# New order, engine split, first transfers and 38 instead of 53 warming pieces for a two-layer transformer on eight cores

## The chip, the cores and the metric

One Trainium2 chip, all eight cores. Each core runs the same program on its own data: core 2b + s computes 256 of the 512 tokens of batch element b, and for that the keys and values of all 512. No core waits for another. The metric is device time in microseconds (us) of the slowest core, from one launch.

The engines are called as the profile calls them: PE is TensorE (matmuls), DVE is VectorE, ACT is ScalarE, POOL is GpSimd, SP is SyncE, which here only starts transfers.

## The reference, cut to what matters

Two transformer layers of width 256 with 16 heads of 16, 4 x 512 tokens, in float32. Layer 0 is modulated by a vector `cond`, layer 1 by a small net on the same vector.

```
# layer 0
ada = silu(cond) @ ada_w.T + ada_b                 # g1, g2, s1, s2, sh1, sh2
h = ln(x) * (1 + s1) + sh1
q, k, v = split(h @ qkv_w.T + qkv_b);  q, k = rope(q), rope(k)
x = x + (softmax(q k^T / 4) v @ proj_w.T + proj_b) * g1
h2 = ln(x) * (1 + s2) + sh2
x = x + (gelu(h2 @ fc1_w.T + fc1_b) @ fc2_w.T + fc2_b) * g2
# layer 1
tp = swiglu(cond @ w_t1 + b_t1) @ w_t2 + b_t2      # shift1, scale1, shift2, scale2
h = rms(x) * g1 * (1 + scale1) + shift1
q, k, v = split(h @ w_qkv + b_qkv);  q, k = rope(q), rope(k)
x = x + softmax(q k^T / 4) v @ w_ao + b_ao
h = rms(x) * g2 * (1 + scale2) + shift2
x = x + swiglu(h @ w_fc + b_fc) @ w_fo + b_fo
```

## The kernel before, in words

The work is cut into 738 *pieces*: `(engine, kind, arguments)`. `natural_order` (line 258) lists them; a table `ORDER` (line 291) gives for each kind the places in the whole program at which its pieces stand, in turn; `program` (line 386) sorts by place. Each engine executes its own pieces strictly in that order (`whole_program`), and a piece waits by semaphores for what it needs, so a piece that waits holds up everything behind it on its engine. The places come from a planner, as numbers written into the file. A second pair of tables names the engine of the kinds that several engines can do: `USUALLY` (line 127) for the kind, `ELSEWHERE` (line 132) for single pieces. `LOADS` (line 122) is the order of the first transfers.

Arguments: `u` is the layer, `h` or `qh` the half of the tokens (0: the core's own 256, 1: the other 256), `op` 0 for Q and 1 for K, `n` one of 12 attention *steps*. A step is four heads of one half of the queries: steps 0 to 7 are layer 0 (both halves), steps 8 to 11 layer 1 (own half only). The pieces that matter here, with their line in the profile:

- `warm` (L735): one 128x512 matmul of zeros into a free bank. It computes nothing and keeps PE active. Before there are 53.
- Norm: `stats` (DVE, L1103 to L1116), `root` (POOL, L1697), `rows` (L1127 on DVE, L1442 on ACT), `turn` (PE transposes, L796), `modulate` (L1389 DVE, L1462 ACT); then `bias` adds the next bias row to x (L1308 DVE, L1707 POOL).
- Modulation vectors: `mod_0` (two vector products, L742), `lift`, `column` (L761); `gates` (four matmuls, L771; DVE L1055); the time net `net_1`, `net_2` (L742).
- Projections: `qk` (8 matmuls, L809), `take` (ACT L1474 or DVE: bias, out of PSUM), rope by `sine` (L1317), `cosine` (L1140, POOL L1657), `rotate` (L1148), `high` and `low` (rounded value and remainder; L1362, L1326, POOL L1725), `scatter` (32 matmuls, L839, into four banks), `place` (two pieces per scatter, ACT L1503 and L1506, DVE L1415 and L1418: into the K and Q tiles of heads). `v` (8 matmuls, L821), `take_v` (L1159).
- A step: four `peaks` (L857: Q K^T, tokens by keys), each followed by `reduce` (DVE, L1172: the largest score of each row); `top` (DVE L1191: transpose of the maxima) and `top_row` (SP: four transfers that put them into a spare row of Q), or for the first step of a layer `row` (PE L894) and `put`; four `scores` (L878: K Q^T with the maximum taken off), four `exp` (ACT, L1525), four `values` (L936); `lanes`, `inverse`, `output`, `back` (DVE or POOL: divide by the sum, turn); after two steps `project` (L948), after a half `residual` (L1273).
- In layer 1 keys come in two parts: steps 8 to 11 run first on the own half (reduce L1172 `half_top`, `half`, `hold`), and, when the other half has come through layer 0, on the second: then `factor` (PE L910), `rescale` (L1213) and `merge` join the two parts.
- MLP: `high_h`, `low_h`, four `up` (L975), `hidden` (ACT: GELU L1568 in layer 0, SiLU L1573 in layer 1), `gated` (layer 1), `high_a` and `low_a` (L1299, L1601; L1340, L1739), four `down` (L998). Its weights come in 20 chunks through two stage buffers: `load_w` (SP), `gate_w` (layer-0 down weights times the gate), `high_w` (L1373 DVE, L1585 ACT: rounded), `low_w` (L1353 DVE, L1752 POOL: remainder). A buffer is free for chunk c + 2 when `low_w` of chunk c is done.

PSUM: six banks in three pairs are a ring (`places`, line 443); a piece takes the banks whose readers come earliest in the program, and waits for those readers. A scatter takes two pairs, a peaks or scores piece one. The whole of layer 1's first weights (`w1`, 1 MB) lies over the weights of the time net, so its transfer waits for `net_2`.

The order is a plain list, for instance:

```
("sp", "load"): (5, 8, 9, 10, 22, 25, 26, 41, 44, 47, 54, 71, 86, 91, 93, 100, 124, 144, 265, 400),
("pe", "qk"): (39, 42, 63, 68, 419, 420, 503),
("any", "take"): (40, 43, 65, 79, 422, 425, 513),
```

## Time and profile before

| what | value |
|---|---|
| device time, three runs | 203.04, 203.01, 201.53 us; median 203.01 |
| profiled execution | 203.01 us |
| its span on the slowest core (core 5) | 201.2 us |
| spans of the cores | 199.9, 199.7, 199.4, 200.1, 199.1, 201.2, 198.8, 199.3 us |
| mean granted TensorE clock of the cores | 0.983, 0.991, 0.982, 0.991, 0.991, 0.981, 0.999, 0.989 |
| transferred | 13.29 MB |

The profile is of one execution, on its slowest core. The span runs from the first to the last instruction; the device time has some more around it. A busy share counts instructions from start to end; matmuls overlap each other, and their ends are modelled. The granted clock is a share of full speed: 0.50 is the lower of TensorE's two levels.

### The profile page before, as it was taken

Reading aid. Unit: us, or ns where it says so; the run is one execution under the profiler, and the core shown is the slowest. Engines: PE = TensorE matmul, PEld = TensorE weight load, DVE = VectorE, ACT = ScalarE, POOL = GpSimd, SP = SyncE. Lnnn points to the kernel's source line nnn. Section 1 sums busy time; section 2 is a strip of 40 time slices with the busy share of each in tenths; the row PEclk is TensorE's granted clock in tenths of the full one; section 3 lists DMA queues with packets and bytes.
Section 4 is the critical chain, followed back from the end, with each engine's and each line's share of the span. In section 5 each row is a group of like instructions: output and inputs, shape, how many; then the busy total and the mean of one; then the engine's idle time right before and its main releaser. Section 6 shows DMA issues by size and latency. Waiting matters only on the chain.

```text
span 201.2 us, 4226 instructions; the slowest of 8 cores (198.8 to 201.2 us)
## 1 busy us (share of the span) xinstructions
PE 174.9 (87%) x1559; PEld 121.4 (60%) x1559; DVE 148.0 (74%) x297; ACT 104.5 (52%) x151; POOL 60.8 (30%) x68
## 2 busy tenths in 40 slices
PE   7688889888989999999976999968799988969993
PEld 5466644454434454887745988745455544649993
DVE  3669957899989877955477299897969998662652
ACT  2015850446957758978215567135675479052440
POOL 0410075374542301393134630225213020220500
PEclk9999997999999999999999999999969999999999
DMA  5899143502035100001026000003101303000001
GB/s 135 146 259 330 69 119 96 179 1 56 1 106 209 57 4 0 0 4 52 5 41 272 0 3 0 0 4 106 41 18 54 96 11 108 0 3 0 0 3 52
DMA packets 6628, 13.29 MB, mean 66 GB/s; under 512 B 1488, under 2 KB 2000, under 8 KB 6352
## 3 DMA queue, kind: packets, MB, share of 16 engines
q1 hardware_dynamic: 6608, 13.02, 22.1%
q8 instruction: 13, 0.21, 0.4%
q14 instruction: 7, 0.06, 0.1%
HBM read 12.70 MB, written 0.26 MB: 64 GB/s over the span
## 4 chain that ended last, share of the span: by engine, by line
PE 51%; DVE 16%; issue 15%; ACT 7%; POOL 6%; DMA 2%; DVEq 0%; ACTq 0%; POOLq 0%
PE ring L975 9%; PE ps_o L936 8%; DVE top L1172 8%; PE ps_b L998 7%; PE ring L857 6%; PE ring L839 4%; PE ring L878 4%; ACT pr L1525 4%; PE ring L809 4%; DVE half_top L1172 2%; DMA xs<-in_x 2%; PE ring L821 2%; PE ring L771 2%; POOL rstd L1697 1%; POOL wl L1752 1%
## 5 line engine op out<-in xcount | busy, mean ns | idle before, releaser
L1525 ACT ACTIVATE pr<-ring 128x1024 f32<-128x1024 f32 x48 | 47.7, 1024 | 24.0 <-PE ring L878 21.7
L1172 DVE TENSOR_REDUCE top<-ring 128x2 fp32r<-128x1024 f32 (+1 forms) x48 | 48.0, 1040 | 7.2 <-PE ring L857 6.9
L1752 POOL TENSOR_TENSOR wl<-stage,wh 128x512 fp32r<-128x512 f32 x15 | 19.7, 1319 | 51.8 <-DVE wh L1373 42.2
L857 PE MATMUL ring<-kt,qt 64*128 64x512 f32 (+1 forms) x128 | 24.2, 410 | 5.8 <-DVE half_top L1172 2.0
L936 PE MATMUL ps_o<-pr,va 128*17 128x256 f32 x384 | 27.2, 387 | 1.0 <-ACT pr L1525 0.8
L878 PE MATMUL ring<-qt,kt 64*128 64x256 f32 x192 | 21.7, 318 | 1.9 <-ACT pr L1525 0.7
L857 PEld LDWEIGHTS ring<-kt,qt 64*128 64x128 f32 x128 | 11.3, 186 | 19.7 <-issue 5.2
L878 PEld LDWEIGHTS ring<-qt,kt 64*128 64x128 f32 x192 | 14.7, 190 | 11.9 <-issue 4.4
L735 PE MATMUL ring<-calm 128*128 128x512 f32 x53 | 19.2, 477 | 2.1 <-DVE calm L1021 1.5
L809 PE MATMUL ring<-hf,wf 128*128 128x256 f32 x56 | 13.1, 383 | 2.0 <-ACT hf L1462 1.3
L975 PE MATMUL ring<-hh,wh 128*128 128x256 f32 x64 | 13.4, 291 | 1.6 <-DVE hh L1281 1.6
L936 PEld LDWEIGHTS ps_o<-pr,va 128*17 128x17 f32 x384 | 8.4, 96 | 10.4 <-issue 5.6
L1697 POOL TENSOR_TENSOR rstd<-rstd,minus_half 128x2 f32<-128x2 f32 (+1 forms) x9 | 5.8, 651 | 28.8 <-DVE rstd L1110 18.4
L735 PEld LDWEIGHTS ring<-calm 128*128 128x128 f32 x53 | 10.9, 218 | 5.2 <-DVE calm L1021 1.5
L1474 ACT ACTIVATE raw<-ring,col 128x256 f32<-128x256 f32 x14 | 5.9, 471 | 14.6 <-PE ring L809 14.6
L809 PEld LDWEIGHTS ring<-hf,wf 128*128 128x128 f32 x56 | 10.3, 190 | 4.3 <-issue 1.9
L975 PE MATMUL ring<-hh,wl 128*128 128x256 f32 x64 | 12.7, 280 | 0.0
L998 PE MATMUL ps_b<-wl,act_h 128*128 128x256 f32 x48 | 12.5, 294 | 0.0
L1172 DVE TENSOR_REDUCE half_top<-ring 128x2 fp32r<-128x512 f32 x16 | 10.5, 686 | 2.5 <-PE ring L857 2.5
L998 PE MATMUL ps_b<-wh,act_h 128*128 128x256 f32 x48 | 11.9, 281 | 0.0
L975 PEld LDWEIGHTS ring<-hh,wh 128*128 128x128 f32 x64 | 9.9, 188 | 2.7 <-DVE hh L1281 2.1
L975 PEld LDWEIGHTS ring<-hh,wl 128*128 128x128 f32 x64 | 9.8, 188 | 0.0
(141 smaller groups left out, 311.3 us busy)
## 6 DMA issues: line engine op xcount, KB each, us to landing
...
wf<-in_w_t SPq DMA_DIRECT2D x1, 1024.0 KB, 5.7
wf<-in_w_f SPq DMA_DIRECT2D x1, 1024.0 KB, 5.8
...
qt<-top_t SPq DMA_DIRECT2D x40, 1.0 KB
...
```

The source lines that it names most:

```text
L735: nc.tensor.matmul(place("warm", i), calm[:, 0:P], calm[:, :], start=True, stop=True).then_inc(signal["pe", "warm"], 1)
L809: last = nc.tensor.matmul(bank[:, f * TH:(f + 1) * TH], w[:, k, c:c + P], hf[:, k, tokens(h)], start=(k == 0), stop=(k == KC - 1))
L839: last = nc.tensor.matmul(to, sel[rows, part, a, first:first + P], src[rows, slot, f, :], start=(n == 0), stop=(n == 3))
L857: last = nc.tensor.matmul(found[:, e, :], qt[rows, qh, g, a, t * P:(t + 1) * P], kt[rows, g, a, keys_of(u, c)], start=True, stop=True)
L878: last = nc.tensor.matmul(pair[:, e, s * TH:(s + 1) * TH], kt[rows, g, a, t * P:(t + 1) * P], qt[rows, qh, g, a, :], start=True, stop=True)
L936: last = nc.tensor.matmul(ps_o[32 * h:32 * h + HD + 1, n % 2, :], va[:, t, QUAD * g + h, :], pr[:, 2 * pr_pair(n, tp) + h // 2, h % 2, s, ...
L975: last = nc.tensor.matmul(dst, wp[:, k, c:c + P], hp[:, k, tokens(h)], start=(first and k == 0), stop=(hp is hl and k == KC - 1), skip_gro ...
L998: last = nc.tensor.matmul(ps_b[:, t * C:(t + 1) * C], ap[:, slot, s, t * P:(t + 1) * P], wp[:, f, :], start=(f == 0 and t == 0 and wp is w2l),
L1172: nc.vector.tensor_reduce(to.rearrange("p (e c) -> p e c", e=2)[:, :, a * TT + t], found_of(n, m, c), AX_X, ALU.max, negate=True).then_inc ...
L1525: nc.scalar.activation(pr[:, 2 * pr_pair(n, tp) + a].rearrange("p e s t -> p e (s t)"), pair_of("scores", n, m)[:, :, :], ACT.Exp, scale=SCALE
L1697: nc.gpsimd.tensor_tensor(rstd[:, s], rstd[:, s], minus_half[:, 0:TT if p == BOTH else 1], ALU.pow).then_inc(signal["pool", "root"], 1)
L1752: nc.gpsimd.tensor_tensor(wl[:, chunk_at(c)], stage[c % NSTAGE][:, :], wh[:, chunk_at(c)].bitcast(F32), ALU.subtract).then_inc(signal["poo ...
```

## The change

Two numbers and three tables of the program change; the code of the pieces stays.

`NWARM` goes from 53 to 38. `LOADS` has another order. `ELSEWHERE` puts some 60 pieces on another engine. `ORDER` gives nearly every piece a new place. There are 723 pieces now.

PE's order at four places, with `T1` for the turn of the other half's tokens in layer 0's first norm:

- Start, before: 14 warm, mod_0 0, column 0, turn, 2 warm, K, Q (own half), warm, T1, 2 warm, K (other), K scatter, warm, Q (other), Q scatter, 2 warm, K scatter (other), mod_0 1, warm, peaks. After: warm, mod_0 0, warm, column 0, turn, 3 warm, K, T1, Q, mod_0 1, K (other), K scatter, Q (other), Q scatter, v, K scatter (other), warm, net_1, column 1, peaks. From peaks 0 to peaks 4 there is one warm before, seven after.
- Between the layers, before: project, net_2, column 3, 4 warm, turn (layer 0), 3 warm, turn (layer 1), up, K, Q, up, up, up, K scatter, down, Q scatter, down, peaks. After: project, net_2, 5 warm, column 3, 3 warm, turn, warm, turn, K, Q, up, up, up, K scatter, up, Q scatter, down, peaks; the other three downs stand among the peaks of steps 8 to 10.
- Before the last turn: before 10 warm, after 7.
- Last MLP: before up, up, up, up, down, down, down, down. After up, up, down, up, up, down, down, down.

DVE's order at the start: after, take (K) is on DVE, the second of each pair of `place` for Q, for the other half's K and (later) the other half's Q is on DVE, and v's `take_v`, a `low_w` and `mod_0` 1 stand ahead of the first `reduce`. In layer 1, POOL has two of the four `rescale`. The GELU of the last `hidden` of layer 0's first half stands behind the last `exp` of layer 0 and not ahead of the last six.

The diff, cut to its core:

```diff
@@ -113,14 +113,14 @@
-NWARM = 53
+NWARM = 38
 STEPS = [(u, qh, g) for u in range(LAYERS) for qh in query_halves(u) for g in range(NQ)]
 TURNED = [n for n, step in enumerate(STEPS) if step == (step[0], 0, 0)]
 MLPS = [(u, h, fp) for u in range(LAYERS) for h in query_halves(u) for fp in range(PAIRS)]
-LOADS = ("x0", "cond", "ada0", "col", "eye", "k0", "x1", "q0", "trig0", "trig1", "proj0", "ada1", "ada2",
-         "row_v", "v0", "grow", "t1", "row", "t2", "w1")
+LOADS = ("x0", "cond", "ada0", "col", "eye", "k0", "x1", "trig0", "q0", "ada1", "v0", "trig1", "ada2", "t1",
+         "row_v", "proj0", "grow", "row", "t2", "w1")
@@ -130,24 +130,26 @@
            "output": "dve", "lift": "act"}
 ELSEWHERE = {
-    **{("bias", *at): "dve" for at in ((0, 0, 1), (0, 1, 1))},
-    **{("cosine", *at): "pool" for at in ((0, 0, 1), (1, 1, 0))},
-    **{("gate_w", *at): "dve" for at in ((7,),)},
-    **{("high", *at): "dve" for at in ((0, 1, 0), (0, 0, 0), (0, 1, 1), (1, 0, 0))},
-    **{("high_a", *at): "act" for at in ((0, 0, 0), (0, 0, 2), (1, 0, 0), (1, 0, 2), (1, 0, 3))},
-    **{("high_w", *at): "dve" for at in ((0,), (1,), (2,), (7,), (8,), (10,), (13,), (17,), (18,))},
-    **{("hold", *at): "act" for at in ((8,), (9,), (11,))},
+    **{("bias", *at): "dve" for at in ((0, 1, 0), (1, 0, 0), (1, 1, 0))},
+    **{("cosine", *at): "pool" for at in ((0, 0, 1),)},
+    **{("high", *at): "dve" for at in ((0, 0, 0), (0, 1, 1), (1, 0, 0))},
+    **{("high_a", *at): "act" for at in ((0, 0, 1), (0, 0, 3), (0, 1, 0), (0, 1, 1), (0, 1, 2), (1, 0, 0), (1, 0, 3))},
+    **{("high_h", *at): "act" for at in ((0, 1),)},
+    **{("high_w", *at): "dve" for at in ((4,), (7,), (9,), (10,), (12,), (18,))},
+    **{("hold", *at): "act" for at in ((9,),)},
     **{("lift", *at): "dve" for at in ((0,), (1,))},
-    **{("low", *at): "dve" for at in ((0, 1, 0), (0, 0, 0), (0, 1, 1), (1, 0, 0))},
-    **{("low_a", *at): "dve" for at in ((0, 0, 2), (0, 0, 3), (0, 1, 1), (0, 1, 2), (1, 0, 1), (1, 0, 2), (1, 0, 3))},
-    **{("low_h", *at): "dve" for at in ((1, 0),)},
-    **{("low_w", *at): "dve" for at in ((10,), (11,), (15,), (16,), (19,))},
-    **{("modulate", *at): "dve" for at in ((0, 0, 0, 2), (0, 1, 0, 2), (0, 1, 1, 2), (1, 0, 1, 0))},
-    **{("output", *at): "pool" for at in ((1,), (7,))},
-    **{("place", *at): "dve" for at in ((1, 0, 0, 1), (1, 1, 1, 1))},
+    **{("low", *at): "dve" for at in ((0, 1, 0), (0, 0, 0), (1, 1, 1))},
+    **{("low_a", *at): "dve" for at in ((0, 0, 1), (0, 0, 2), (1, 0, 2), (1, 0, 3))},
+    **{("low_h", *at): "dve" for at in ((0, 0), (0, 1), (1, 0))},
+    **{("low_w", *at): "dve" for at in ((0,), (8,), (9,), (10,), (14,), (18,))},
+    **{("modulate", *at): "dve" for at in ((0, 0, 0, 2), (0, 1, 0, 2), (1, 0, 0, 2), (1, 0, 1, 0), (1, 1, 0, 1))},
+    **{("output", *at): "pool" for at in ((1,), (3,), (5,), (9,))},
+    **{("place", *at): "dve" for at in ((0, 0, 0, 1), (0, 1, 1, 1), (0, 0, 1, 1), (1, 1, 0, 1), (1, 0, 0, 1))},
+    **{("rescale", *at): "pool" for at in ((8,), (11,))},
     **{("rotate", *at): "pool" for at in ((0, 0, 1),)},
-    **{("rows", *at): "act" for at in ((1, 0, 0, 2), (1, 0, 1, 0), (1, 0, 1, 1), (1, 1, 0, 0))},
+    **{("rows", *at): "act" for at in ((1, 0, 1, 0), (1, 0, 1, 1), (1, 1, 0, 0))},
     **{("sine", *at): "dve" for at in ((0, 1, 0), (0, 0, 0), (0, 1, 1), (1, 1, 0), (1, 0, 0), (1, 1, 1))},
+    **{("take", *at): "dve" for at in ((0, 1, 0), (1, 1, 0))},
 }
@@ -290,97 +292,96 @@
...
-    ("pe", "warm"): (1, 2, 3, 4, 6, 7, 11, 13, 14, 15, 16, 21, 24, 27, 35, 38, 46, 51, 57, 67, 81, 85, 94, 128,
-        388, 389, 390, 391, 403, 404, 406, 479, 508, 512, 605, 668, 669, 673, 679, 680, 682, 686, 688, 689,
-        690, 691, 692, 693, 696, 698, 701, 702, 708),
-    ("sp", "load"): (5, 8, 9, 10, 22, 25, 26, 41, 44, 47, 54, 71, 86, 91, 93, 100, 124, 144, 265, 400),
...
-    ("pe", "mod_0"): (29, 92),
...
-    ("dve", "mod_0"): (32, 105),
-    ("pe", "gates"): (107,),
-    ("dve", "gates"): (117,),
...
-    ("pe", "net_1"): (125,),
-    ("dve", "net_1"): (140,),
...
-    ("pe", "net_2"): (385,),
-    ("dve", "net_2"): (405,),
...
-    ("pe", "turn"): (33, 48, 305, 402, 410, 495, 498, 694, 703),
-    ("any", "modulate"): (34, 60, 306, 408, 411, 497, 500, 695, 705),
...
-    ("pe", "qk"): (39, 42, 63, 68, 419, 420, 503),
-    ("any", "take"): (40, 43, 65, 79, 422, 425, 513),
...
-    ("pe", "scatter"): (64, 74, 87, 176, 435, 446, 539),
-    ("any", "place"): (73, 77, 88, 89, 90, 96, 177, 182, 436, 437, 447, 454, 541, 542),
-    ("pe", "v"): (113, 137, 486, 586),
-    ("dve", "take_v"): (119, 149, 501, 594),
...
-    ("dve", "residual"): (283, 394, 395, 477, 482, 681, 683, 734, 736),
-    ("any", "high_h"): (307, 409, 706),
-    ("any", "low_h"): (308, 412, 707),
-    ("pe", "up"): (318, 320, 333, 335, 413, 421, 423, 433, 709, 711, 717, 720),
-    ("act", "hidden"): (324, 328, 337, 341, 416, 431, 432, 434, 710, 712, 721, 724),
...
-    ("pe", "down"): (346, 351, 378, 379, 439, 451, 461, 467, 723, 728, 730, 732),
...
-    ("any", "rescale"): (624, 639, 648, 663),
...
+    ("pe", "warm"): (1, 13, 23, 25, 26, 73, 91, 95, 122, 127, 145, 149, 156, 384, 385, 387, 390, 391, 394, 396,
+        397, 402, 499, 514, 515, 562, 645, 650, 659, 675, 676, 677, 679, 680, 682, 683, 686, 692),
+    ("sp", "load"): (2, 3, 4, 8, 10, 16, 19, 22, 27, 28, 29, 44, 47, 48, 61, 62, 68, 183, 263, 382),
...
+    ("pe", "mod_0"): (12, 37),
...
+    ("dve", "mod_0"): (18, 90),
+    ("pe", "gates"): (110,),
+    ("dve", "gates"): (120,),
...
+    ("pe", "net_1"): (76,),
+    ("dve", "net_1"): (113,),
...
+    ("pe", "net_2"): (380,),
+    ("dve", "net_2"): (408,),
...
+    ("pe", "turn"): (20, 34, 309, 400, 409, 500, 501, 684, 688),
+    ("any", "modulate"): (21, 36, 324, 403, 410, 503, 509, 685, 689),
...
+    ("pe", "qk"): (32, 35, 38, 58, 411, 412, 510),
+    ("any", "take"): (39, 40, 54, 67, 413, 418, 517),
...
+    ("pe", "scatter"): (53, 59, 72, 172, 430, 437, 538),
+    ("any", "place"): (63, 64, 74, 75, 81, 84, 173, 174, 431, 432, 438, 439, 539, 540),
+    ("pe", "v"): (60, 98, 488, 590),
+    ("dve", "take_v"): (78, 114, 496, 607),
...
+    ("dve", "residual"): (293, 381, 386, 485, 486, 669, 670, 719, 720),
+    ("any", "high_h"): (325, 407, 690),
+    ("any", "low_h"): (327, 416, 691),
+    ("pe", "up"): (328, 331, 332, 349, 417, 422, 429, 434, 694, 698, 702, 705),
+    ("act", "hidden"): (329, 333, 334, 361, 423, 424, 435, 445, 695, 701, 703, 711),
...
+    ("pe", "down"): (354, 356, 366, 367, 441, 460, 468, 482, 700, 714, 717, 718),
...
+    ("any", "rescale"): (615, 628, 647, 656),
...
```

## Rows read from the trace of the kernel before

**Rows 1.** The page: the span, the busy shares, and the row of the warming pieces.
```profile
span 201.2 us, 4226 instructions; the slowest of 8 cores (198.8 to 201.2 us)
...
PE 174.9 (87%) x1559; PEld 121.4 (60%) x1559; DVE 148.0 (74%) x297; ACT 104.5 (52%) x151; POOL 60.8 (30%) x68
...
L735 PE MATMUL ring<-calm 128*128 128x512 f32 x53 | 19.2, 477 | 2.1 <-DVE calm L1021 1.5
```
**Rows 2.** The page: the chain that ended last, by engine, shares of the span.
```profile
PE 51%; DVE 16%; issue 15%; ACT 7%; POOL 6%; DMA 2%; DVEq 0%; ACTq 0%; POOLq 0%
```
**Rows 3.** Windows: busy us of PE, PEld, DVE, ACT, POOL; granted clock, DMA, GB/s.
```profile
0.00:27.95 27.95, 22.16 (x195) 16.45 (x195) 17.87 (x50) 11.61 (x18) 6.61 (x18) 1.00 0.63 170
27.95:53.55 25.60, 22.51 (x173) 11.93 (x173) 22.58 (x30) 11.00 (x15) 14.36 (x17) 0.93 0.30 88
53.55:101.95 48.40, 46.04 (x470) 29.50 (x470) 35.53 (x60) 33.23 (x41) 15.47 (x13) 1.00 0.14 46
...
125.05:149.00 23.95, 19.86 (x162) 13.47 (x163) 18.99 (x41) 11.45 (x17) 6.61 (x6) 0.93 0.13 35
149.00:174.85 25.85, 23.21 (x215) 13.37 (x214) 22.84 (x50) 15.55 (x22) 5.18 (x4) 1.00 0.18 53
```
**Rows 4.** Timeline of PE, start to 18 and at 174: start us, us, what, count.
```profile
1.46 5.47 PE L735 MATMUL ring<-calm 128*128 128x512 f32 x14 [1.46 <-DVE calm L1021]
...
11.52 3.69 PE L809 MATMUL ring<-hf,wf 128*128 128x256 f32 x16 [0.76 <-DVE hf L1389]
...
15.28 0.60 PE L796 MATMUL ring<-eye,xn 128*128 128x128 f32 x4
...
17.15 1.97 PE L809 MATMUL ring<-hf,wf 128*128 128x256 f32 x8 [0.80 <-ACT hf L1462]
...
174.44 2.67 PE L735 MATMUL ring<-calm 128*128 128x512 f32 x10
```
**Rows 5.** The chain of waits from 20 to 36: start us, us, what.
```profile
21.34 1.11 ACT kt L1503
...
22.55 1.24 PE ring L839 x30
...
29.61 3.48 PE ring L771 x4
```
**Rows 6.** Timeline of DVE from the first maximum on.
```profile
27.95 3.49 DVE L1172 TENSOR_REDUCE top<-ring 128x2 fp32r<-128x1024 f32 x3 [0.91 <-PE ring L857]
...
33.56 1.23 DVE L1172 TENSOR_REDUCE top<-ring 128x2 fp32r<-128x1024 f32 x1 [1.46 <-PE ring L857]
```
**Rows 7.** Timeline of all engines between the layers, 102 to 121.
```profile
103.08 0.33 SPq L686 DMA_DIRECT2D wf<-in_w_f  x1
...
109.72 1.28 ACT L1568 ACT_TABLE_LOAD   x1
...
111.00 3.61 PE L809 MATMUL ring<-hf,wf 128*128 128x256 f32 x16
...
117.31 1.60 POOL L1725 TENSOR_TENSOR low<-turned,high 128x512 fp32r<-128x512 f32 x1 [1.61 <-ACT high L1483]
...
117.69 1.78 DVE L1140 TENSOR_TENSOR turned<-raw,trig 128x512 f32<-128x512 f32 x1
...
119.39 0.68 DVE L1317 TENSOR_TENSOR sines<-raw,trig 128x512 f32<-128x512 f32 x1
```
**Rows 8.** The page, transfers: KB each, median us from issue to landing.
```profile
wf<-in_w_f SPq DMA_DIRECT2D x1, 1024.0 KB, 5.8
```
**Rows 9.** Timeline of DVE: the residual of layer 0's last down.
```profile
131.24 0.41 DVE L1273 TENSOR_TENSOR xs<-ps_b,xs 128x256 f32<-128x256 f32 x1
```
**Rows 10.** DVE by line and shape: count, busy us, mean ns.
```profile
L1373 DVE CAST wh<-stage 128x512 fp32r<-128x512 f32 x9 | 4.4, 494 | 0.6 <-DMA stage<-in_w_split 0.5
...
L1353 DVE TENSOR_TENSOR wl<-stage,wh 128x512 fp32r<-128x512 f32 x5 | 3.9, 772 | 0.0
...
L1213 DVE TENSOR_TENSOR held<-held,factors 128x256 f32<-128x256 f32 x4 | 1.5, 404 | 0.0
```

More of the change, by code:

```diff
@@ L375 @@
[L375 to L383 removed]
[3 rows of a table added]
+    ("act", "silu"): (6,),
+    ("dve", "silu"): (7,),
+    ("pool", "select"): (24,),
+    ("pool", "pick"): (404,),
@@ new lines @@
+    ("pe", "row"): (105, 566),
+    ("dve", "put"): (108, 576),
+    ("act", "put"): (118, 573),
[3 rows of a table added]
+    ("act", "exp"): (123, 134, 144, 153, 157, 168, 170, 182, 193, 199, 206, 207, 225, 231, 234, 240, 244, 252,
[5 rows of a table added]
+    ("dve", "lanes"): (166, 205, 229, 260, 285, 311, 345, 369, 634, 640, 654, 661),
+    ("dve", "top"): (139, 171, 176, 211, 245, 276, 295, 561, 575, 597, 613),
+    ("sp", "top_row"): (151, 180, 184, 212, 249, 298, 318, 588, 605, 630),
+    ("dve", "inverse"): (209, 265, 340, 373, 641, 662),
@@ L384 @@
+    ("sp", "store"): (721, 722),
 }
```

91 lines of the change are left out of this document (39 added, 52 removed), and 24 rows, old and new, of the table ORDER.

## The prediction

> **What bounds the kernel now.** I read the page first: TensorE (PE) is busy 87% of the span, VectorE (DVE) 74%, ScalarE (ACT) 52%, GpSimd (POOL) 30% [rows 1]. The chain that ended last agrees: half of it is PE, a sixth DVE, and 15% is time in which nothing shown was waited for [rows 2]. But 19.2 us of PE's busy time are the 53 warming pieces, which compute nothing [rows 1], so third I cut the span at places where the program turns from one limit to the next [rows 3]. The reader is to see four kinds of stage. Up to 27.95 (norms, first projections, rope) PE is busy 22.16 us, but 23 warming pieces of 0.48 are in that: less than half is useful, and it waits for others. From 27.95 to 53.55 DVE works 22.58 of 25.6 us: its 16 maxima feed everything. From 53.55 to 101.95 PE works 46.04 of 48.4 us without one warming piece: what is late here is late at the end. From 125.05 to 174.85 PE and DVE are both at eight to nine tenths. The rest is a short chain and the second MLP on PE. The cores' spans lie between 198.8 and 201.2 us [rows 1]; the slowest sets the time.
>
> The profiled execution took 203.01 us, 1.8 of it outside the span of 201.2. The other two took 203.04 and 201.53, so 203.01 is the median itself, and I sum from it.
>
> **The change, stage by stage.** The 270 PE pieces, 224 DVE pieces and the rest compute the same; order, engine and transfers differ, and 15 warming pieces go. By mean durations DVE gets some 3 us more work, POOL 2 more, ACT 3 less. No engine's total is the bound, so I follow the path. Durations without a group are means by line.
>
> *Start to the first maximum (27.95).* Before, 14 warming pieces run from 1.46 without a rest. They take 5.47 us, 0.39 each, whereas ten in a row at 174.44 take 2.67, 0.27 each [rows 4]: the clock stands at its lower level (1.2 GHz) first and goes to 2.4 during the row. After, one warming piece stands there, and PE is empty until the first weights land. So the first products (8 matmuls, 1.85 at full clock: 16 took 3.69 [rows 4]) may run at half speed, 3.7. They start at 11.5 as now, since modulate still follows the first turn, and end at 13.4 to 15.2. Neither hurts: PE's next piece, the turn of the other tokens, waits for its norm until 15.28 [rows 4]. That wait is the cover; if the clock is still low past it, the first rival begins.
> The real cost is order. The Q products now stand behind that turn, not ahead of it. So: turn ends 15.9, Q products 1.97 to 17.9, second vector product 0.64 to 18.5, K products 1.97 to 20.5, K scatter 1.24 to 21.7 [rows 4, 5]. The Q scatter takes the same banks, so it waits for both places, both still on ACT, 1.11 each: 23.9; scatter to 25.1. Then v, again eight such matmuls, 1.97, moved ahead: 27.1. K scatter of the other tokens to 28.3, place to 29.5, first peaks 0.5, first maximum at 30.1. That is **+2.2**. The transfers hide: x1 keeps its place, and trig0 ahead of q0 changes no operand that comes last. Bounds: +0.5, if DVE and ACT overlap better than my sum, and +3.5, if a transfer or a low clock holds one product.
>
> *The maxima (27.95 to 53.55).* DVE's list now has 16 maxima (three in 3.49, 1.16 each: 18.5 [rows 6]), put, net_1, v, gates, three tops and lanes (3.4), and two pieces that come in, a place of 1.28 and a cast of 0.42; one v, one cast and mod_0 are gone. With 0.6 of waiting for PE's row and gates it is 24.2 us. Now it takes 25.6, of which 1.46 is one wait [rows 6]: the four gate matmuls took 3.48 [rows 5], twice 1.74, in a dip of the granted clock to its lower level (the stage's mean is 0.93 [rows 3]). So **-1.4**, the loss of that dip.
>
> *PE's stage (53.55 to 101.95).* The same pieces, no warming piece before and none after: **0**. Below, the 2.4 us of idle could close, -2; above, +1.5, as the GELU and exp tables are now exchanged within the last step (a load is 1.28 [rows 7]).
>
> *Between the layers (101.95 to 125.05).* Now the K and Q products of layer 1 stand behind the first up piece and start at 111.00 [rows 7]. After, they stand ahead of it, and what comes last for them is their weights: issued at 103.08, 5.8 to landing, so 108.9 [rows 7, 8]. Products to 112.6, three up pieces of 1.5 to 117.1. K's rope runs beside them: from 110.8, take 0.94, sine, cosine and the low half of h 0.7 each, rotate 0.84, high 0.63, low on POOL 1.38: 116.7. So the K scatter starts at 117.1, not 119.2. The next up and both places (now on ACT and DVE, side by side) to 119.8; Q's low part is done by then; scatter, down, peaks: 122.7, not 125.05. That is -2.4 here, but one down piece (1.5) has been put off.
> Here a rule speaks against the change. DVE's cosine at 117.69 took 1.78, the like instruction at 119.39 took 0.68: POOL's low was running from 117.31 [rows 7]. The same meeting is planned again, with Q's sine or cosine, and 1.1 for it is in 119.8. The Trainium skill, "SBUF — State Buffer", section "Who interferes with whom", says that a DVE instruction with two SBUF inputs and a GpSimd instruction that reads SBUF exclude each other, and that the one issued first keeps the other out for its whole length. This row agrees (1.1 us). By that rule four more POOL pieces are four more such meetings at most.
>
> *Layer 1, first half of the keys (125.05 to 149.0).* Three downs, not two, lie among the maxima: 11 maxima of 0.69 and 0.8 of small pieces put the last down's residual at 131.1 against 131.24 [rows 9]. From it to the second half's first maximum stand residual, stats, root, rows, turn, modulate, K products, rope, scatter and place, 14.4 by durations, and four maxima queued ahead on DVE, 2.4: 16.8 against 17.8. So of the 2.4 only **-1.1** is left. Bounds: -4, if the earlier scatters pull everything, and +1, if the weights land 2 us later.
>
> *Second half of the keys (149.0 to 174.85).* DVE loses two casts (0.49 each) and two subtractions (0.77), two rescales (0.40) [rows 10] and an output (0.43), and gets a hold (0.41) and a bias (0.66): -2.7. On the path is what stood ahead of the last top, one cast and one subtraction: **-1.2**; behind it transfers and exps on ACT decide. Bounds: -2.7 and +0.3. A rescale on POOL is not in the trace; the nearest, an output of the same 128x256, is 0.62 there against 0.43: I take 0.2, hidden by the values pieces, and 0.2 on the path at worst.
>
> *Last norm and MLP (from 174.85): 0.* Seven warming pieces stand ahead of the turn, not ten; it waits for ACT either way. Two downs now stand between ups. The first needs its factors 3.9 us after its up ends; one up (2.9) and its own first half (0.95) cover that.
>
> *Sum.* +2.2 - 1.4 + 0 - 1.1 - 1.2 = -1.5, so 201.5. But a dip of the clock will fall somewhere on the slowest core again; at most places it costs little, and I add 0.4. **201.9 us**, which is no change that could be told: about 1%, 2.0 us, is what a measurement of this kernel can tell.
>
> **Rivals.**
> *The head stays at the low clock (slower).* Place: PE from 15.9. It decides once the clock has not risen when that turn ends. Then Q's and K's products cost 1.9 more each and the first scatter 1.2, together 5, of which ACT and DVE hide some 0.5: 206.4. For it: the row of 14 shows how much unbroken work went ahead of the rise, and it is gone. Against it: three warming pieces and 3.7 us of products stand right ahead of the turn. The Trainium skill, "TensorE: Matmul & The Clock Gate", section "What's actually happening", calls the lower clock the default that activity lifts; the row of 14 agrees. By it alone the first products run at half clock, which the sum hides.
> *The gain between the layers is kept (faster).* The whole 2.4 stays, as PE and DVE rest about a fifth of the first half of the keys [rows 3], and 1.3 behind the last top comes too: 201.9 - 1.3 - 1.3 = 199.3. Against it: the residual of the last down comes no earlier.
> *POOL's pieces get in the way.* Two more meetings like that at 117.69 on the path, 2 x 1.1: 204.1, hardly to be told.
>
> **How the numbers follow.** Forecast 0.42 (its own range 199.9 to 204), kept gain 0.29, slow head 0.17, POOL 0.12. Faster by over 1% (under 201.0): 0.29 and 0.07 of the forecast, 0.36. Slower (over 205.0): 0.17 and 0.03 of the forecast, 0.20. Same: 0.44. Range: 198.6 to 206.2, from just below the faster rival to about the slower one; it takes in the bounds of the single terms as far as they don't all fall to one side.
>
> **What would show it.** Right: the first products at half speed, but the turn still waiting for its norm; the first maximum near 30; the stage of maxima near 24 us; the layer-1 products some 7 us after the second vector product of the time net, the first peaks some 21 after it. Wrong: a first maximum by 28, a clock that is low past 16, or a third stage of other than 47 to 50 us.

## The result and the profile after

The changed kernel takes 212.15 us (median; 211.87 to 214.34) where the kernel before takes 203.04 in the same session: a ratio of 1.0447, 95% interval 1.0407 to 1.0487. It is slower by 9.1 us, outside my range (198.6 to 206.2). In the runs below, on three chips, many executions of every kernel, the one before too, hold long stretches at a granted clock of 0.81 on some or all of the cores, so I read each experiment in cores without such a stretch (mean clock 0.94 or more) and give the median span of those cores; by this measure the changed kernel has 209.0 (39 of 40 cores), and the kernel before 199.6 (the eight cores of its profile).

The page of the changed kernel, beside [rows 1]: span, busy shares, and the warming pieces.

```profile
span 210.1 us, 4203 instructions; the slowest of 8 cores (207.5 to 210.1 us)
...
PE 178.2 (85%) x1544; PEld 124.5 (59%) x1544; DVE 150.2 (71%) x299; ACT 101.3 (48%) x145; POOL 61.6 (29%) x72
...
L736 PE MATMUL ring<-calm 128*128 128x512 f32 x38 | 15.9, 483 | 1.9 <-DVE calm L1022 1.5
```

PE is the first surprise. The warming pieces fell from 19.2 to 15.9 us, and yet PE is busy 3.3 us longer than in [rows 1]: the others, whose matmuls are the same as before, take 6.6 us more. (The lines of the program are one higher than before.)

The windows of the changed kernel on its slowest core, cut at the same events as [rows 3]: first maximum, the fifth step's first maximum, second vector product of the time net, first maximum of layer 1, first one of the second half of the keys, last top, last projection piece, first up of the last MLP, end. Columns as there; the number behind the five engines is the granted clock.

```profile
0.00:29.44 29.44, 20.94 (x205) 15.49 (x205) 20.54 (x55) 10.90 (x18) 4.72 (x16) 1.00 0.67 182
29.44:54.10 24.66, 21.54 (x159) 11.29 (x159) 22.60 (x28) 11.32 (x13) 10.17 (x10) 1.00 0.14 39
54.10:104.22 50.12, 47.50 (x466) 30.52 (x464) 37.38 (x64) 33.51 (x42) 18.85 (x17) 0.94 0.26 73
104.22:129.31 25.09, 21.20 (x184) 17.36 (x183) 17.93 (x40) 9.78 (x20) 9.11 (x12) 0.92 0.19 53
129.31:152.72 23.41, 19.75 (x181) 14.16 (x179) 18.15 (x42) 13.98 (x20) 7.39 (x7) 1.00 0.09 25
152.72:168.10 15.38, 13.80 (x99) 8.27 (x101) 12.21 (x25) 7.20 (x12) 4.53 (x4) 0.89 0.13 35
168.10:178.14 10.04, 8.92 (x104) 4.76 (x96) 6.99 (x20) 7.39 (x10) 1.40 (x2) 1.00 0.18 54
178.14:186.28 8.14, 4.09 (x18) 2.66 (x18) 5.92 (x17) 2.60 (x4) 2.71 (x3) 0.95 0.00 0
186.28:210.13 23.85, 20.50 (x144) 19.97 (x144) 8.50 (x16) 4.62 (x10) 2.70 (x2) 0.86 0.04 12
```

Against the profiled core before, with the stages of [rows 3] cut in the same way, these are +1.5 in the head, -0.9 in the maxima, +1.7 in PE's stage, +1.5 between the layers and in the first half of the keys together, +0.7 up to the last top, +0.1 up to the last projection piece, +1.0 up to the first up, +3.5 from there on: the 8.9 between the spans. Nothing is lost in one place, but four stages have a clock under 0.95. Narrow windows of the same core show where:

```profile
83.10:86.30 3.20, 3.20 (x26) 1.83 (x19) 1.55 (x3) 1.74 (x2) 0.00 (x0) 0.50 0.19 65
97.40:106.10 8.70, 8.70 (x75) 6.33 (x64) 5.03 (x12) 1.07 (x3) 1.27 (x1) 0.81 0.21 62
113.80:117.10 3.30, 3.30 (x9) 2.59 (x8) 0.18 (x1) 0.00 (x0) 0.00 (x0) 0.50 0.14 52
161.60:164.80 3.20, 3.09 (x12) 2.52 (x11) 1.83 (x6) 2.31 (x4) 0.98 (x2) 0.50 0.31 83
185.50:192.20 6.70, 5.92 (x27) 5.93 (x28) 1.32 (x3) 0.40 (x2) 0.00 (x0) 0.50 0.01 2
```

The clock stands at its lower level of 1.2 GHz (0.50) in four of them (a *fall*, from here on), and PE is busy nearly throughout: what a fall costs, it costs in work that runs slower. All eight cores have the last fall, one between 108 and 117 and one between 158 and 166; four have the one near 83. Before, no core has one ahead of the last MLP, four of eight have one between the layers, and four have one between 136 and 150. In the head the column shows 1.00 throughout, for both kernels; that the clock is low at its start is told by the durations, as in [rows 4].

What did PE wait for ahead of them? The timeline of all engines at the first fall, then between the layers, then ahead of the last MLP (start us, us, what, in brackets what ended the idle time ahead):

```profile
79.04 1.27 POOL L1708 TENSOR_TENSOR xs<-xs,row 128x512 f32<-128x512 f32 x1
79.11 2.62 DVE L1128 TENSOR_SCALAR xn<-xs,mv,rstd 128x256 f32<-128x256 f32 x2 [0.81 <-POOL rstd L1698]
80.27 1.31 POOL L1753 TENSOR_TENSOR wl<-stage,wh 128x512 fp32r<-128x512 f32 x1
...
81.88 0.63 PE L797 MATMUL ring<-eye,xn 128*128 128x128 f32 x4 [1.92 <-DVE xn L1128]
...
107.72 0.73 DVE L1128 TENSOR_SCALAR xn<-xs,mv,rstd 128x256 f32<-128x256 f32 x2
...
108.64 1.27 POOL L1708 TENSOR_TENSOR xs<-xs,row 128x512 f32<-128x512 f32 x1
108.71 1.87 DVE L1131 TENSOR_SCALAR xn<-xs,rstd 128x256 f32<-128x256 f32 x2 [0.26 <-POOL rstd L1698]
...
110.64 0.66 PE L797 MATMUL ring<-eye,xn 128*128 128x128 f32 x4 [1.23 <-DVE xn L1131]
...
110.91 1.26 POOL L1753 TENSOR_TENSOR wl<-stage,wh 128x512 fp32r<-128x512 f32 x1
110.96 1.23 DVE L1087 SCALAR_TENSOR_TENSOR mod<-small,col 128x2 f32<-128x2 f32 x1
...
113.42 5.38 PE L810 MATMUL ring<-hf,wf 128*128 128x256 f32 x16 [2.13 <-DVE hf L1390]
...
181.97 0.69 DVE L1354 TENSOR_TENSOR wl<-stage,wh 128x512 fp32r<-128x512 f32 x1
182.13 0.93 POOL L1698 TENSOR_TENSOR rstd<-rstd,minus_half 128x1 f32<-128x1 f32 x1 [0.45 <-DVE rstd L1117]
...
183.03 1.25 POOL L1753 TENSOR_TENSOR wl<-stage,wh 128x512 fp32r<-128x512 f32 x1
183.09 1.35 DVE L1131 TENSOR_SCALAR xn<-xs,rstd 128x256 f32<-128x256 f32 x1 [0.44 <-POOL rstd L1698]
...
184.50 0.44 PE L797 MATMUL ring<-eye,xn 128*128 128x128 f32 x2 [1.54 <-DVE xn L1131]
```

The rows piece at 107.72 is the measure: 0.73 for its two instructions. At 79.11 the same piece took 2.62, with two POOL instructions issued around it; at 108.71 its like took 1.87, with the bias that the change moved to POOL 0.07 us ahead of it; an instruction of 128x2 elements at 110.96 took 1.23, with a POOL low part 0.05 ahead. Each time the turn or the products on PE wait for that DVE instruction; I call this a *meeting*. Ahead of the last MLP it goes both ways: the root on POOL at 182.13 runs beside a low part on DVE and takes 0.93, where the kernel before has 0.55 for it. The layer-1 products then took 5.38 in place of 3.61 [rows 7].

My theory (A and C in the expectations) was: DVE's pieces on PE's path are held up by POOL's (C), PE rests, and the clock falls behind the rest (A). The rows show a rest ahead of three of the falls; the one near 161 is not among them. The rival B: order and transfers make the loss by themselves.

### The profile page after: what moved, and what is told of

Read it like the earlier page. It is cut to its first block and busy times, and to the rows that moved or that the text cites. A ratio compares the mean times of both kernels' runs of the same rounds, so it can differ in the third digit from the quotient of the medians.

```text
span 210.1 us, 4203 instructions; the slowest of 8 cores (207.5 to 210.1 us)
## 1 busy us (share of the span) xinstructions
PE 178.2 (85%) x1544; PEld 124.5 (59%) x1544; DVE 150.2 (71%) x299; ACT 101.3 (48%) x145; POOL 61.6 (29%) x72
## 5 line engine op out<-in xcount | busy, mean ns | idle before, releaser
L858 PE MATMUL ring<-kt,qt 64*128 64x512 f32 (+1 forms) x128 | 25.3, 418 | 4.2 <-ACT pr L1526 0.8
L1753 POOL TENSOR_TENSOR wl<-stage,wh 128x512 fp32r<-128x512 f32 x14 | 17.8, 1274 | 32.2 <-ACT wh L1586 19.3
L879 PEld LDWEIGHTS ring<-qt,kt 64*128 64x128 f32 x192 | 14.6, 190 | 11.3 <-DVE top L1173 4.6
L810 PE MATMUL ring<-hf,wf 128*128 128x256 f32 x56 | 15.2, 423 | 3.0 <-DVE hf L1390 2.4
L736 PE MATMUL ring<-calm 128*128 128x512 f32 x38 | 15.9, 483 | 1.9 <-DVE calm L1022 1.5
L976 PE MATMUL ring<-hh,wh 128*128 128x256 f32 x64 | 14.9, 317 | 1.1 <-DVE hh L1282 1.1
L976 PE MATMUL ring<-hh,wl 128*128 128x256 f32 x64 | 13.9, 301 | 0.0
L1586 ACT ACTIVATE wh<-stage 128x512 fp32r<-128x512 f32 x14 | 8.8, 628 | 9.0 <-DMA stage<-in_w_split 9.0
L976 PEld LDWEIGHTS ring<-hh,wh 128*128 128x128 f32 x64 | 11.2, 214 | 2.0 <-DVE hh L1282 1.4
L797 PE MATMUL ring<-eye,xn 128*128 128x128 f32 x28 | 5.3, 306 | 7.8 <-DVE xn L1131 2.8
L1726 POOL TENSOR_TENSOR low<-turned,high 128x512 fp32r<-128x512 f32 x4 | 5.4, 1360 | 21.4 <-PE ring L840 10.5
```

Source lines behind the costliest of these rows:

```text
L736: nc.tensor.matmul(place("warm", i), calm[:, 0:P], calm[:, :], start=True, stop=True).then_inc(signal["pe", "warm"], 1)
L810: last = nc.tensor.matmul(bank[:, f * TH:(f + 1) * TH], w[:, k, c:c + P], hf[:, k, tokens(h)], start=(k == 0), stop=(k == KC - 1))
L858: last = nc.tensor.matmul(found[:, e, :], qt[rows, qh, g, a, t * P:(t + 1) * P], kt[rows, g, a, keys_of(u, c)], start=True, stop=True)
L879: last = nc.tensor.matmul(pair[:, e, s * TH:(s + 1) * TH], kt[rows, g, a, t * P:(t + 1) * P], qt[rows, qh, g, a, :], start=True, stop=True)
L976: last = nc.tensor.matmul(dst, wp[:, k, c:c + P], hp[:, k, tokens(h)], start=(first and k == 0), stop=(hp is hl and k == KC - 1), skip_gro ...
L1586: nc.scalar.activation(wh[:, chunk_at(c)], stage[c % NSTAGE][:, :], ACT.Copy).then_inc(signal["act", "high_w"], 1)
```

## The experiments

The runs are numbered in the order in which they follow. First the medians of undisturbed cores (their number), with those of the kernel before on the same chip; e3 and e7 have too few to be used. Then the medians of whole launches, which are the metric: by these only the two mended kernels, e10 and e12, are under the kernel before; the 0.81 stretches are in these times. The changed kernel itself was not run on these chips.

| run | cores | median | before | launches | before |
|---|---|---|---|---|---|
| e1 | 50 | 207.1 | 199.8 | 214.0 | 210.5 |
| e2 | 10 | 204.7 | 199.8 | 211.8 | 210.5 |
| e3 | 4 | - | 199.8 | 215.5 | 210.5 |
| e4 | 32 | 200.4 | 199.8 | 210.8 | 210.5 |
| e5 | 10 | 206.5 | 199.6 | 213.5 | 211.1 |
| e6 | 50 | 202.0 | 199.6 | 211.5 | 211.1 |
| e7 | 7 | - | 199.6 | 223.4 | 211.1 |
| e8 | 26 | 205.2 | 199.6 | 217.8 | 211.1 |
| e9 | 31 | 208.5 | 199.4 | 213.1 | 210.3 |
| e10 | 48 | 198.1 | 199.4 | 205.9 | 210.3 |
| e11 | 28 | 201.3 | 199.4 | 210.9 | 210.3 |
| e12 | 34 | 198.3 | 199.9 | 208.0 | 210.4 |

**Last gap filled.** Fifteen places are added to the list of warming pieces.

```diff
-NWARM = 38
+NWARM = 53
     ("pe", "warm"): (
...
+        667.05, 667.1, 683.05, 683.1, 683.15, 683.2, 683.25,
+        686.05, 686.1, 686.15, 686.2, 686.25, 692.05, 692.1, 692.15,
```

> The changed kernel with 15 more warming pieces, all between the last products of the projection and the first up piece of the last MLP. Theory A (the clock falls because PE rests there): the granted clock no longer falls ahead of the ups, the first two up pieces take 3.1 and 3.0 us and not 5.49 and 3.31, so 2.7 us less: 209.4. The stretch from the last projection piece to the first up (8.1 us) stays as it is, since it ends on DVE. Theory B (the clock has nothing to do with what PE rests; order and waits make the loss): the first up stays at 5.5 us, and the time at 212.2.

Timeline of PE on core 2, the projection's last matmuls to the first up's; then the windows of its last two stages:

```profile
178.27 3.14 PE L736 MATMUL ring<-calm 128*128 128x512 f32 x12
...
185.70 0.47 PE L976 MATMUL ring<-hh,wh 128*128 128x256 f32 x2 [0.46 <-issue]
```

```profile
177.50:185.70 8.20, 7.12 (x30) 4.98 (x31) 5.98 (x17) 2.60 (x4) 2.73 (x3) 1.00 0.01 2
185.70:207.40 21.70, 17.95 (x144) 17.25 (x144) 8.45 (x16) 4.61 (x10) 2.70 (x2) 0.99 0.04 13
```

No core shows a fall ahead of the ups; the first two take 3.1 and 3.0 on all eight cores. From first up to last residual it is 18.7 and not 21.1: 2.4 for the clock. The gap itself (8.2) is as long as in the changed kernel. Theory A holds here; B doesn't. The median is 1.9 under the changed kernel's; 2.7 was forecast.

**Rows pieces on ACT.** In this kernel the rows piece of layer 0's second block doesn't subtract the mean, as ACT's form of it has none.

```diff
-("rows", *at): "act" for at in ((1, 0, 1, 0), (1, 0, 1, 1), (1, 1, 0, 0))
+("rows", *at): "act" for at in ((1, 0, 1, 0), (1, 0, 1, 1), (1, 1, 0, 0), (0, 1, 0, 2), (1, 0, 0, 2), (1, 1, 0, 1))
+("low_w", *at): "dve"  also for (19,), its place 693 -> 688.5
```

> The changed kernel with three rows pieces moved from DVE to ACT and the last low part of a weight from POOL to DVE, so that none of them meets a POOL piece. Theory C (DVE's pieces are held up behind POOL's, and PE's rests and the falls of the clock follow from that): the turn at 81.88 comes about 1.6 us earlier, the layer-1 products 2.2 us earlier and at full clock (1.9 and not 3.46 us), the gap ahead of the last up shrinks from 8.1 to about 7.1: 1 + 2.2 + 1.6 + 1.0 = 5.8 less, 206.3; if the ups also keep the clock, 203.6. Theory A alone (too few warming pieces, whatever DVE does): the dips stay, and only the waits go, 3 to 4 less, 208.5. Theory B (the new order itself, transfers included, is later): within 1 of 212.2.

Core 0, all engines between the layers, and the window from the second vector product to layer 1's first maximum:

```profile
106.03 1.29 POOL L1708 TENSOR_TENSOR xs<-xs,row 128x512 f32<-128x512 f32 x1
106.09 1.25 DVE L1085 COPY mod<-small 128x2 f32<-128x2 f32 x1
106.09 0.91 ACT L1443 ACTIVATE xn<-xs,rstd 128x256 f32<-128x256 f32 x2 [2.97 <-POOL rstd L1698]
...
108.91 2.43 PE L810 MATMUL ring<-hf,wf 128*128 128x256 f32 x10 [1.19 <-DMA wf<-in_w_f]
```

```profile
101.59:123.30 21.71, 19.25 (x182) 16.01 (x182) 16.03 (x37) 10.53 (x22) 9.14 (x12) 1.00 0.18 61
```

The same instruction beside the same POOL bias takes 0.91 on ACT. DVE now has a copy of two columns there, and that one is held (1.25). The products come 7.3 after the second vector product and wait for their weights, as I had forecast, at full clock; the first maximum comes after 21.7 and not 25.1. No core falls at 82 any more, but PE's stage is only 0.4 shorter (47.2 for the 47.6 of undisturbed cores): the turn there waits 1.0 for an exp on ACT, which now has the rows piece among its exps. Two of eight still fall between the layers, and all ahead of the last MLP, where the gap shrank by only 0.2; there the piece stands behind a modulate on ACT. So C is borne out between the layers and only in part at its other two places, and the median is 4.3 under the changed kernel's, not 5.8.

**Gap between the layers filled.** Thirteen warming pieces at places 403.05 to 403.25 and 410.05 to 410.4.

> The changed kernel with 13 more warming pieces around the second turn between the layers, 5 ahead of it and 8 behind. Theory A: the clock stays up there, the first layer-1 product group takes 1.9 us and not 3.46, and the start of the products (9.2 us behind the second vector product) doesn't move: 1.7 less, 210.4. Theory C says the same of the clock, and that the waits stay. Theory B: nothing changes, 212.2.

Both product groups take 1.89, on all cores, but they start 10.0 after the second vector product (core 2): the last of the 13 pieces stood in front of them. They are done 13.6 after it, against 14.6: 1.0 gained, not 1.7. By the first maximum it is gone (25.3, at a granted clock of 0.81 from 117 on).

**Nine pieces out of the kernel before.** Places 668, 669, 673, 679, 680, 682, 698, 701 and 702 are dropped.

> The kernel before with nine warming pieces taken out of the last gap (none between the two projection pieces, seven behind them, one behind each turn, as the changed kernel nearly has). Theory A: the clock falls ahead of the last MLP and the first two ups take 5.5 and 3.3 us: 2.7 more, 205.7. Theory C: the rests are shorter here than in the changed kernel, as no DVE piece is held up, and the clock may hold: 203.0.

Of the four undisturbed cores of the profile three now fall there; their first up takes 4.4 to 4.6, not 3.1. A is right in kind and too large: the fall costs 1.4 (19.1 from first up to last residual on a core that fell, 17.6 on the one that didn't), and the median is 0.6 higher, not 2.7. That the longer rests of the changed kernel make its fall the dearer one is not shown: in the run with the head warmed, below, the last gap is the changed kernel's (8.14 us), and the first up takes 4.4 to 4.6 on five cores and 5.5 on three. The same gap costs 1.3 to 1.5 on some cores and 2.4 on others.

**All gaps filled**, 36 pieces: those of e1, seven ahead of the turn at 81.88, nine around the second turn between the layers, five ahead of the scatter at 149.66.

> The changed kernel with 36 more warming pieces, in every place where PE rests over 1 us: 7 ahead of the turn at 81.88, 4 and 5 around the second turn between the layers, 5 ahead of the last scatter at 149.66, and 15 in the last gap. No engine but PE gets another instruction. Theory A (each fall of the clock follows a rest of PE): no core shows 0.5 at 82, at 108 to 115, at 158 to 161 or at 182 to 185; 1.5 + 1.6 + 0.7 + 2.7 less on a core that had all four, span near 203 in place of 207.5 to 210.1. The waits stay: 9.2 us from the second vector product to the layer-1 products, 8.1 from the last projection piece to the first up. Theory B (order and waits alone): span 207 and more.

Windows of core 6:

```profile
101.46:125.10 23.64, 21.53 (x193) 17.55 (x192) 17.99 (x39) 9.76 (x20) 9.15 (x12) 1.00 0.16 56
125.10:149.70 24.60, 21.55 (x186) 14.91 (x184) 18.16 (x41) 13.99 (x20) 7.39 (x7) 1.00 0.10 27
```

On the two undisturbed cores (6 and 7) the falls at 82, 108 to 117 and 182 to 185 are gone, and the waits are not: 23.64 between the layers where the run with rows on ACT has 21.71. That separates the two: 1.5 for the clock, 1.9 for the meetings. Three misses: the fall near 158 stays (15.3 us up to the last top), the five pieces ahead of the scatter cost 1.2 (24.6 for 23.4), and the spans are 204.7 and 206.8, not near 203.

**Meetings out, rest filled.** DVE pieces on the path kept apart from POOL's, the last MLP's downs behind its ups:

```diff
 rows    (1,0,0,2)                   dve  -> act
 bias    (0,0,1) (0,1,1)             pool -> dve, places 326 -> 348.5, 401 -> 427.5
 bias    (1,1,0)                     dve  -> pool, 709 -> 699.5
 low_w   7, 19                       pool -> dve, 337 -> 327.5, 693 -> 693.6
 low_w   18                          678 -> 693.3
 down    (1,0,0)                     700 -> 705.5
 warm    23 pieces in the gaps left
```

> The changed kernel with the DVE pieces on the path kept apart from POOL's (one rows piece on ACT; the biases of the first and the second block and three low parts on DVE at places where it has time; the third bias on POOL), with the last MLP's first down piece behind the fourth up piece, and 23 more warming pieces in what gaps stay. Theory C (meetings, and the clock behind them): second vector product to first maximum of layer 1 21.5 us and not 25.3; last projection piece to first up 7.2 and not 8.1; first up to last residual 17.8 and not 21.1; no fall of the clock in these places; span 207.7 - 3.8 - 0.9 - 3.3 - 0.7 = 199. Theory A alone (only the clock matters): span as with all gaps filled, 203. Theory B (the new order is slower by itself): 206 and more.

Core 1 is the only one without a fall. Its rows piece and turn of the first block, with no POOL instruction beside them; then its windows: PE's stage, between the layers, last projection piece to first up, and from there on.

```profile
78.81 0.73 DVE L1128 TENSOR_SCALAR xn<-xs,mv,rstd 128x256 f32<-128x256 f32 x2 [0.81 <-POOL rstd L1698]
...
79.69 0.63 PE L797 MATMUL ring<-eye,xn 128*128 128x128 f32 x4
```

```profile
53.80:99.50 45.70, 44.96 (x466) 29.02 (x464) 37.19 (x65) 33.46 (x42) 16.33 (x15) 1.00 0.27 79
99.50:121.20 21.70, 20.65 (x190) 17.09 (x189) 15.58 (x39) 10.58 (x22) 8.22 (x11) 1.00 0.19 62
170.00:179.05 9.05, 6.17 (x27) 4.49 (x28) 6.17 (x18) 2.60 (x4) 1.08 (x2) 1.00 0.01 2
179.05:199.50 20.45, 17.28 (x144) 17.08 (x144) 6.22 (x14) 4.63 (x10) 3.83 (x3) 1.00 0.04 14
```

PE's stage is 45.7, where undisturbed cores of the changed kernel had 47.6: the meeting at 79 cost 1.9 there (2.62 against 0.73 for the piece), and the new order with these moves is worth 2.7 against the 48.4 of [rows 3]. The gap ahead of the up got longer, 9.05: low parts 18 and 19 are that up's own weights, and I had put them behind its high part. My mistake, mended below. No core falls at 82 or between the layers. But six of eight fall at 180 to 185, ahead of the last MLP, where none was forecast, and six between 154 and 158. Core 1's span is 199.5, as forecast, with the loss of the longer gap in it; the median is 202.0.

**Order of the head back.** Second turn behind the Q products, first v behind the first peaks.

```diff
 turn    34 -> 35.5
 v       60 -> 97.5
 take_v  78 -> 102.5
```

> The changed kernel with the Q products ahead of the second turn again and the first v products behind the first peaks, as before. If the order costs what the head is later: first maximum at 27.5 and not 29.3, and as nothing behind it gains room, the same 1.8 less at the end, span 206 to 208. If the first products at half clock or the transfers set it: first maximum at 29, and no change. If the late v is then what the stage behind waits for: first maximum at 27.5, but the third stage takes it back.

The first maximum comes at 28.8 to 29.8 on the four cores without a fall there, not 27.5 (on the four with one, at 30.1 to 31.6), and the stage of maxima takes 27.0, not 24.7. So the old order by itself gives the head nothing back, and the early v, which I had charged with 2.0, is worth 2.3 one stage later.

**Both together.**

> The kernel without meetings and with filled gaps, and the order of the head as before. If the terms add up: its span less 1.8, 197.2, which is under the 198.8 to 201.2 of the kernel before. If the stage of the maxima or PE's stage swallows the head's gain: 199.

The terms do not add up as written: 28.9 for the head, 26.9 for the maxima (core 2), and a median 3.2 above the run without the old head. The old order loses inside the new one.

**Head warmed.** Thirteen pieces more ahead of the first vector product.

> The changed kernel with 14 warming pieces ahead of the first vector product, as before, and not one. If the low clock costs the head: the first vector product 0.64 and not 1.08, the first turn 0.63 and not 1.09, the first products 1.0 earlier, the first maximum at 28.2 and not 29.3, and the span about 1.0 less. If the head's loss is the order (the step of the prediction: turn and norm hide the low clock): first maximum still at 29.3, nothing gained. The rest of the profile, dips included, as in the changed kernel.

Timeline of PE, core 2; in the changed kernel the same pieces took 1.08, 1.09 and 1.97, from 7.96, 9.89 and 12.17.

```profile
8.07 0.64 PE L743 MATMUL ring<-pr,val 128*32 128x128 f32 x16 [0.61 <-DMA pr<-in_w_ada]
...
9.36 0.63 PE L797 MATMUL ring<-eye,xn 128*128 128x128 f32 x4
...
11.25 1.97 PE L810 MATMUL ring<-hf,wf 128*128 128x256 f32 x8 [0.55 <-DVE hf L1390]
```

The first products come 0.9 earlier, and the first maximum at 28.0 to 28.4 on four cores: 1.0 to 1.1 for the low clock, as written. On the other four the second product group comes later, at 14.9 to 16.0 for 13.9 to 14.4, and takes some of it back; on core 5 the second norm waits until 12.67 for the transfer of x. The median is 0.5 lower, not 1.0.

**All mended.** e6 without the five pieces ahead of the scatter, with the 13 of e9, and with the first up's weights ready in time:

```diff
 high_w  18      665 -> 655
 low_w   18      dve -> pool, 678 -> 657
 low_w   19      pool -> dve, 693 -> 688.5
```

> The changed kernel's order with everything that the runs so far put down as loss taken back: 14 warming pieces at the start, DVE's pieces on the path kept apart from POOL's, the weights of the last MLP's first up prepared earlier, its first down piece behind the fourth up, and 18 warming pieces more between the layers and in the last gap. From the run without meetings, a core without a fall of the clock: 199.5 - 1.9 (last projection piece to first up 7.2 and not 9.1) - 1.0 (head) = 196.6, against 198.8 of the kernel before on such a core. If the falls of the clock near 155 stay on most cores, 197.5 to 198.5. If the new order is no better than the old where nothing disturbs it: 198.8 and more.

Windows of core 5, which has no fall, in the stages of the changed kernel; left out are the maxima (24.60), layer 1's first half (23.40) and the stretch from the last top on (10.20), which are as long there:

```profile
0.00:28.00 28.00, 23.53 (x218) 17.47 (x218) 20.46 (x54) 10.88 (x18) 4.73 (x16) 1.00 0.65 191
...
52.60:98.40 45.80, 45.06 (x470) 29.06 (x469) 37.26 (x66) 33.50 (x42) 16.40 (x15) 1.00 0.27 80
98.40:120.00 21.60, 20.56 (x188) 16.99 (x188) 15.56 (x38) 10.53 (x22) 8.24 (x11) 1.00 0.19 61
...
143.40:157.60 14.20, 12.43 (x101) 7.13 (x101) 12.22 (x25) 7.27 (x12) 4.53 (x4) 1.00 0.13 39
...
167.80:174.90 7.10, 6.20 (x27) 4.52 (x28) 4.71 (x16) 2.60 (x4) 1.08 (x2) 1.00 0.01 2
174.90:195.30 20.40, 17.27 (x144) 17.07 (x144) 6.84 (x15) 4.63 (x10) 3.84 (x3) 1.00 0.04 14
```

The changed kernel's windows are longer by 1.4 in the head, 4.3 in PE's stage, 3.5 between the layers, 1.2 up to the last top, 1.0 ahead of the up and 3.5 behind it. The kernel before on its one core without a fall up to the last MLP has 27.6, 24.0, 48.4, 23.6, 22.7, 14.7, 10.0, 7.1 and 20.7: 198.8. So the new order, mended and undisturbed, is 3.5 us faster than the old on one core each; on the same chip, the four cores of this kernel with a mean clock of 0.998 or more have a median of 195.3, and fifteen of the kernel before 198.6. On most cores falls near 134 (three of eight) and between 147 and 155 (seven) take some of that back: the median is 1.3 under the kernel before, within the 197.5 to 198.5 forecast, and whole runs took 201.8 to 214.9 against 203.1 to 212.0 for the kernel before on that chip, too much spread for an interval.

**A meeting put into the kernel before.**

```diff
 rows    (1,0,0,2)   act -> dve
 bias    (0,1,1)     dve -> pool, 428 -> 403.5
```

> The kernel before with two pieces moved as the change moved them: the rows piece of layer 1's first half from ACT to DVE, and the bias of the second block from DVE to POOL, right behind the second root. No warming piece goes. Theory C: net_2's and the rows piece's DVE instructions wait for the bias, the second turn between the layers comes 1.1 to 1.5 later, PE rests that much longer, the clock falls there on nearly every core and not on half of them, the first maximum of layer 1 comes 25 to 27 after the second vector product and not 23.6, span 1.3 to 3 more: 200.1 to 204. Theory A alone (only the count of warming pieces matters): clock and span as before, 198.8 to 201.2.

Core 3, DVE: an instruction on 128x2 elements waits for the bias.

```profile
105.89 1.27 DVE L1084 COPY mod<-small 128x2 f32<-128x2 f32 x1
```

From the second vector product to the first maximum it is 24.5 on the cores without a fall, 1.0 more than before: the wait is there. The forecast of falls on nearly every core missed: three of eight, against four of eight before. A rest of that length by itself does not decide. The median is 1.9 higher, in the forecast range; part of that lies further on, as the four undisturbed cores without a fall between the layers all have one at 137 to 139, and take 24.3 to 24.6 for layer 1's first half of the keys, against 22.7 without a fall.

**Five more pieces in layer 1**: two each at 500.05 and 509.05, one at 554.5.

> The mended kernel with five more warming pieces in the last stretch where its clock still falls: two ahead of each of the two places in layer 1 where PE waits 0.55 us (the second turn and the products behind it), and one behind the first scores of the last step. If short rests there bring the falls at 134 and near 154: both gone on most cores, 1.2 to 1.5 less on a core that had one, median span of the undisturbed cores near 197 and not 198.1. If the falls there come from DVE's pace and not from these rests: the falls stay, 198. If a warming piece takes the bank that the maxima want: 198.5 and more.

The falls at 134 are gone on all eight cores (three of eight had one in e10); those between 148 and 161 stay on five, and the stretch up to the last top takes 14.7, not 14.2, where none falls. The median, 198.3, is not near 197: the five pieces gain nothing. The fall near 155 does not come from these rests alone; where it comes from stays open.

## Why the prediction was wrong

The steps, as the prediction put them:

- *Head, +2.2 by order, the low clock hidden.* The size came out near (+1.5 on these cores), the cause did not. I had the first products at half clock behind a wait. They ran at full clock (1.97) on five cores; on three they took up to 2.78, and there the wait did cover it. The first vector product and the first turn ran at half on all eight, 0.44 and 0.46 more, and nothing covers these two. The cover itself moved: the second norm waited for the transfer of x before (DVE began it at 12.31), and here only for the first modulate, ahead of it on DVE (11.94); so its turn comes at 14.82, and at 13.90 with the head warmed. Warming the head gave 1.0 back on four cores; undoing the order gave nothing. From 27.6 (median of the eight cores before) to 28.2 (those four) some 0.6 are left for order and transfers, where I had 2.2.
- *Maxima, -1.4.* 24.66, against 24.2 forecast: -0.9, the right cause. But only the profiled core had that dip; the other seven before have 24.0, so most cores lost 0.6 here.
- *PE's stage, 0.* Missed both ways. The new order is worth 2.6 there (45.8). The changed kernel shows +1.7, since the rows piece at 79.11 waits for two POOL instructions (1.9), the clock falls behind it (1.5 on four cores), and two cores stand at 0.81 from 97 on (1.0, cause open).
- *Between the layers, products 7 after the second vector product, first peaks 21 after it.* 9.2 and 24.7 in the changed kernel; 7.3 and 21.2 with the meetings gone. Order and weights were read rightly. What failed is "four more POOL pieces are four more such meetings at most", priced at 1.1 inside Q's rope: I let the rule reach only to DVE instructions with two SBUF inputs. The held ones are the rows pieces (a TENSOR_SCALAR, one tensor and columns) and instructions on two columns (a SCALAR_TENSOR_TENSOR here, a COPY in two of the runs), with 1.0 to 1.9 each. The Trainium skill, "SBUF — State Buffer", section "Who interferes with whom", says in the same list that copy, cast and tensor_scalar can take both ports and then contend as well, and that issue order decides who blocks. These rows agree: a lead of 0.07 us was enough.
- *Layer 1, first half of the keys, -1.1 together with the stage ahead.* +1.5 in the changed kernel. With the meetings gone, 21.7 and 23.4 make 45.1, against 46.3 on the core before without a fall: -1.2. So this term failed by the meetings and the fall ahead of it; its own working came out.
- *Second half of the keys, -1.2.* -0.5 without a fall (14.2 in the mended kernel against 14.7), +0.7 with the fall that all eight cores have: mis-sized.
- *Last norm and MLP, 0, "it waits for ACT either way".* The largest miss, +4.3. The last gap is 1.0 longer: the second rows piece is on DVE and meets a low part that was moved to POOL and is late (1.35, against 0.35 in the mended kernel); only the first waits for ACT. The clock falls on every core (2.4), and the first down ahead of the third up, with a bias on DVE among the downs, costs 1.1 (18.7 with the clock up, 17.6 in the mended kernel). That bias is a meeting too: 1.78 beside a low half on POOL, where the two others on DVE took 0.65 and 0.68. And only one down stands between the ups, not two.
- *"At most places it costs little, and I add 0.4"* is the step that turned the sign. The falls cost 1.5, 1.5, 1.2 and 2.4 where they sat, and the low clock in the head 1.0. I had treated a fall as one event that lands anywhere; they sat at the same places on four to eight of the eight cores, three of the four places behind rests of PE.

Meetings on the path sum to some 4.8 (1.9, 1.9 and 1.0), the clock to 8.6 with the 0.81 stretch, the order of the last MLP to 1.1: 14.5 of the 14.8 between the changed kernel's core and the mended one's. The 2.4 of the last fall was not the same on every core (see e4). The rival of POOL's pieces had the mechanism, with two meetings at 2.2 and no clock behind them; its 204.1 was far too low for that. The rival of the slow head had the low clock in the right stage and the wrong pieces: it was up before 15.9 on every core, and cost 1.0 ahead of that, not 4.5 behind it.

Not settled: why the clock falls behind some rests and not others (the added meeting in the kernel before lengthened the rest and brought no more falls), why the same last gap costs 1.4 on one core and 2.4 on another, what brings the falls near 155 to 161, and the 0.81 on cores 2 and 3. The order of the first transfers was not put back in any run.
